# Issuing the second tile's transposing DMAs ahead of a feed-forward piece's load in the first attention

### Which function is being tuned?

```python
x = x + L0_xattn(layernorm(x), ctx)      # softmax((x Wq + bq)(ctx Wk + bk)^T / sqrt(512)) ctx, one head
x = x + L0_ffn(layernorm(x))             # ternary weights w_up (2048 x 512), w_down; relu squared between
x = x + L1_xattn(layernorm(x), ctx)      # 32 heads, 4 key/value heads, over context and tokens
x = x + L1_ffn(layernorm(x))             # base matrix plus 28 low-rank experts, two chosen per token
```

### What does the change do?

In SyncE's program for each batch, `turn_probs(b, 1)`, which issues the two transposing DMAs of the second tile's probabilities, changes places with `ffn_weights(b, 3)`. In batches 0 and 1 the latter is the load of piece 5; in batches 2 and 3 it is the transpose of ternary piece 3 and the load of piece 5. No instruction is added or removed, and no other engine's program is touched.

```diff
--- before.py
+++ after.py
@@ -650,8 +650,8 @@
                 turn_probs(b, 0)
                 ffn_weights(b, 2)
                 key_store(b, 2)
+                turn_probs(b, 1)
                 ffn_weights(b, 3)
-                turn_probs(b, 1)
                 ffn_weights(b, 4)
                 key_store(b, 3)
                 ffn_weights(b, 5)
```

### What does the profiler show before the change?

The page is one execution under the profiler, slowest core; times in us unless marked ns, Lnnn a source line. Parts: engine busy times, 40 slices in busy tenths (PEclk is TensorE's granted clock), DMA queues, the critical chain, the costliest instruction groups (busy, mean ns, idle before and its releaser), DMA issues.

```text
span 2241.4 us, 37514 instructions
## 1 busy us (share of the span) xinstructions
PE 2177.2 (97%) x14722; PEld 1406.7 (63%) x14726; DVE 1742.4 (78%) x2662; ACT 1299.2 (58%) x1939; POOL 508.5 (23%) x865
## 2 busy tenths in 40 slices
PE   6999998999899999999999999999999999999999
PEld 4545453544576767766767676667676767767765
DVE  5555555568788888878888888888888888888986
ACT  3333232316577676666666676666666666666761
POOL 2888898821100000001000000100000010000000
PEclk8999999999999999999999999999999999999999
DMA  9898999857799899999999899999999999999991
GB/s 255 256 227 276 239 280 255 227 138 159 167 171 198 157 197 164 196 206 195 181 163 194 156 198 216 200 169 175 188 162 190 203 211 171 173 181 166 176 170 38
DMA packets 1192098, 428.18 MB, mean 191 GB/s; under 512 B 1143794, under 2 KB 1143794, under 8 KB 1191922
## 3 DMA queue, kind: packets, MB, share of 16 engines
q1 hardware_dynamic: 1178530, 388.03, 87.6%
q0 software_dynamic: 10240, 33.56, 4.6%
q10 hardware_dynamic: 3152, 4.20, 0.5%
HBM read 98.52 MB, written 45.63 MB: 64 GB/s over the span
## 4 chain that ended last, share of the span: by engine, by line
PE 68%; DMA 2%; DVE 2%; ACT 2%; issue 1%; SPq 0%; POOL 0%; ACTq 0%; DVEq 0%
PE ps L61 22%; PE ps L62 22%; PE ps L63 22%; DMA weightsT<-weights 2%; DVE row_max L1689 1%; ACT weights L1587 1%; ACT weights L1593 1%; PE ps L1943 1%; PE ps L1942 1%; SPq L1471 0%; PE ps L1966 0%; DVE row_max L1691 0%; DVE weightsT L1856 0%; PE ps L2037 0%; DVE row_sum L1697 0%
## 5 line engine op out<-in xcount | busy, mean ns | idle before, releaser
L1587 ACT ACTIVATE weights<-ps,row_max 128x1024 f32<-128x1024 f32 (+1 forms) x512 | 525.0, 1030 | 391.5 <-DVE row_max L1691 390.9
L1689 DVE TENSOR_REDUCE row_max<-ps 128x1 f32<-128x1024 f32 (+1 forms) x512 | 551.7, 1119 | 174.3 <-PE ps L63 174.2
L1670 DVE SCALAR_TENSOR_TENSOR weights<-weights,row_sum 128x1857 f16<-128x1857 f32 x256 | 550.9, 2152 | 12.6 <-ACT weights L1593 12.4
L1593 ACT ACTIVATE weights<-weights,row_sum 128x1857 f16<-128x1857 f32 x256 | 473.0, 1848 | 105.2 <-DMA weightsT<-weights 70.5
L62 PE MATMUL ps<-weightsT,values 128*128 128x256 f16 x1792 | 488.6, 273 | 0.0
L63 PE MATMUL ps<-weightsT,values 128*128 128x256 f16 x1792 | 488.6, 273 | 0.0
L61 PE MATMUL ps<-weightsT,values 128*128 128x256 f16 x1792 | 488.5, 273 | 0.0
L61 PE MATMUL ps<-big,qT 128*128 128x512 f16 (+2 forms) x1152 | 408.7, 357 | 13.6 <-ACT weights L1587 12.0
L62 PE MATMUL ps<-big,qT 128*128 128x512 f16 (+2 forms) x1152 | 407.5, 356 | 0.0
L63 PE MATMUL ps<-big,qT 128*128 128x512 f16 (+2 forms) x1152 | 406.2, 355 | 0.0
L1558 POOL COPY weights<-weights 128x63 f16<-128x63 f16 x256 | 60.3, 236 | 1471.6 <-ACT weights L1593 1471.6
(11 more groups left out here) (276 smaller groups left out, 3404.3 us busy)
## 6 DMA issues: line engine op xcount, KB each, us to landing
values<-v_scr SPq DMA_DIRECT2D x16, 832.0 KB, 5.7
k_scr<-k_stage SPq DMA_DIRECT2D x16, 801.0 KB, 6.5
big<-k_scr SPq DMA_DIRECT2D x16, 801.0 KB, 6.1
ctx_raw<-in_ctx_dram SPq DMA_DIRECT2D x12, 1024.0 KB, 12.6
v_scr<-xT SPq DMA_DIRECT2D x12, 1024.0 KB, 5.9
wp_raw<-in_L_xattn_Wq_dram POOLq DMA_DIRECT2D x32, 256.0 KB, 5.4
fp_raw<-in_L_ffn_w_up_dram SPq DMA_DIRECT2D x16, 512.0 KB, 5.6
wq_scr<-wp_spl POOLq DMA_DIRECT2D x32, 256.0 KB, 6.3
```

The costliest lines, as they stand in the source:

```text
L1587: nc.scalar.activation(sc[:, q, o:o + w], scores_half(f), ACT.Exp, bias=mx[:, q, 2:3], scale=1.0 / (SQ * SX), accum_out=rs[:, q, f:f + 1]) ...
L1593: nc.scalar.activation(hl[:, q, 0, 0:NK], sc[:, q, :], ACT.Copy, scale=rs[:, q, 3:4]).then_inc(h_done, 1)
L1670: nc.vector.scalar_tensor_tensor(dst, src, scale, hi, ALU.mult, ALU.subtract).then_inc(done, 1)
L1689: last = nc.vector.reduce_max(mx[:, q, f:f + 1], scores_half(f), AX.X)
```

### What were the times without the change?

| | us |
|---|---|
| median of 3 timed runs | 2246.66 |
| lowest, highest | 2237.16, 2250.07 |
| the profiled execution | 2243.51 |
| its span in the profile | 2241.4 |
| TensorE busy | 2177.2 (97%) |
| VectorE busy | 1742.4 (78%) |
| ScalarE busy | 1299.2 (58%) |
| GpSimd busy | 508.5 (23%) |
| mean granted clock of TensorE | 0.989 |

### What happened to the run time?

The kernel now needs 0.52% less time.

The changed kernel takes 2234.65 us (median of 20 runs, 2224.06 to 2242.77) against 2246.73 us before (20 runs, 2237.16 to 2252.19): 12.1 us less. The ratio is 0.9948 with a 95% interval of 0.9937 to 0.9958. The forecast was 2231, with a sum of 12.7 us. The profiled execution ran 2237.07 us, 6.4 less than that of before (2243.51), so the two traces account for about half of what the medians show. The other half is chance in which executions were profiled: that of before ran 3.2 us under its median, that of the change 2.4 us over.

What follows compares the result with a forecast made beforehand. TensorE, busy nearly throughout, was taken to bound the kernel. Gains at value tile 3 of 3.7 + 4.5 + 1.7 + 2.8 = 12.7 us over batches 0 to 3 gave 2231 us, range 2219 to 2241.

Steps and rivals of the forecast that it cites:

- The removed waits and the clock: Before `attend(b, 1)` in each batch: TensorE's waits for the transposes, 16.6 us, go, and the low clock behind them, 12 us.
- the gross gain of 28.6 us: First attention, four batches: 16.6 us of waits plus 12 us of low clock, if nothing else came late.
- Value tile 3 and piece 7: Value tile 3 waits 2.8 us behind piece 7's load in batch 0; gains 3.7 us in batch 0, 4.5 in batch 1.
- Batch 2: Value tile 3 comes 4.7 us earlier; a 5.3 us wait drops the clock, costing 3.0: gain 1.7 us.
- Batch 3: Piece 6's load comes earlier, shifting what follows by 3.7 us, less 0.9 for piece 7: gain 2.8 us (1.2 to 4).
- GpSimd's work does not move: GpSimd's work still ends at 452.7 us; of its 19.5 us wait for the first token, 5.9 us are left.
- The total: Sum of the four batches' gains, 3.7 + 4.5 + 1.7 + 2.8 = 12.7 us.
- A: Rival: no new wait worth the name at value tile 3; 20 to 26 us gained, near 2221; chance 0.15.
- B: Rival: the new wait drops the clock in every batch; 3.7 us gained, near 2240, no change; chance 0.2.
- C: Rival: as B, with piece 7's load taking 8.3 us or more in all batches; near 2249 to 2255; chance 0.05.
- D: Rival: SyncE reaches the transposes no earlier because an earlier entry holds it; 2243.5 us; chance 0.02.
- The covers: Piece 5's load, now behind the transposes, costs nothing, at most 0.4 us; by the ring-order rule 0.9 us per batch.

Runs made afterwards that it cites:

- the two half changes: Kernel before with the new order in batches 0 and 1 alone (2236.98 us, 0.9965) or in batches 2 and 3 alone (2239.88 us, 0.9967).
- the first three kernels with plain copies: All transposing DMAs made plain copies: order of before (2220.11 us), changed order (2218.36 us), changed order with piece 7 behind value tile 2's low half (2223.23 us).
- less work on GpSimd: Changed kernel without GpSimd's in-place scaling of weight pieces 32 to 63: 2232.0 us, ratio 0.9938 to the kernel before.
- the first half change: Kernel before with the new order in batches 0 and 1 alone, batches 2 and 3 as before: 2236.98 us, ratio 0.9965.

### Why was the prediction right?

**The removed waits and the clock.** Right in all four batches. The pair was issued at 101.41, ready in time, and the clock stood at 1.00 behind it in each batch. VectorE's end and TensorE's need stood 8.3 to 8.4 us apart, not 8.2 to 8.3, which changes nothing. The 16.6 us of waits and the low clock behind them were gone, so the gross gain of 28.6 us was there; what follows is what other limits took of it.

**Value tile 3 and piece 7.** Right in its place, too dear in batches 0 and 1. The new waits were 1.43 and 1.83 us, forecast at 2.8 or more. The term that was mis-sized is the stretch from the load of piece 7 to value tile 3. In batch 0 the load landed in 5.0 us (taken: 5.7), and from piece 7's start on VectorE to value tile 3 it took 124.06 - 120.78 = 3.3 us, not 4.1: VectorE's first operation on the piece needed 0.77 us, where it had needed 1.36 in the earlier trace rows. Batch 0 gave 5.3 us at value tile 3, against 3.7. Up to the scores of batch 2 (288.29, before at 300.00) both had given 11.7 against 8.2.

**Batch 2.** 2.2 us against 1.7 (scores of batch 3 at 403.70 instead of 417.61, 13.9 in all), and the closeness is luck. Value tile 3 gained 2.7 us over the batches ahead of it, not 4.7: the load of piece 7 did not go 2.5 us earlier within the batch but 1.0 later (338.96, 50.7 us behind the scores' start, before 49.6), and landed in 5.2 us instead of 6.2. The wait at value tile 3 was 3.45 us, not 5.3, and the clock did not fall behind it (1.00), which gave back the 3.0 us taken for it. But the first tile's transposes, which nothing had moved, landed late: the first of the pair took 9.1 us where it had taken 4.0, its issue alone 5.8 us. TensorE waited 2.15 us for them, and the clock was low from about 322.2 to 325.8. That was no step of the sum, and what follows in the batch, piece 7's load included, came later by it.

**Batch 3.** Wrong: forecast +2.8 us, in this execution -7.5 (from 13.9 us ahead to 6.4 at the end of the span). The step that failed is "GpSimd's work does not move. It ended at 452.7". It is right that nothing of the change touches it. But its end is no constant: 452.7, 465.4, 475.4 and 460.0 us in the profiles of before, of the change and of the two half changes. The 5.9 us of spare that I counted were less than this spread. Step by step: TensorE was 13.9 us ahead at the scores of batch 3, and VectorE 15.5 us at piece 6 (451.45 for 466.92), so the shift of 3.7 us taken from piece 6's load was 1.6. The wait for GpSimd took 7.1 us, one for piece 7's load 0.5, and the clock behind value tile 3 (0.50 from 469.7 to 472.0) the last 1.4. In the changed kernel's profile GpSimd fell back by some 7 us between its pieces 34 and 41, for the most part in waits for its own stores (4.71 us in one). Such waits came to 15.6 us in the profile of before, 22.4 in that of the change, 32.0 and 21.1 in those of the half changes, but to 5.3 to 6.6 in those of the first three kernels with plain copies, where the pieces ended at 450.4 to 455.1. So the spread goes with the transposing DMAs of the program. By which way they hold up GpSimd's stores was not tested. Where GpSimd was on time, batch 3 gave 4.2 us (less work on GpSimd) and 0.4 us (batches 2 and 3 alone) in one profile each: the forecast 2.8 lies between, but these are single executions.

**The total.** 12.7 us against 12.1 measured. That the two meet is in part luck: step by step the two traces give 11.7 + 2.2 - 7.5 = 6.4 us. Within them there is compensation: batches 0 and 1 gave 3.5 us more than forecast, and batch 3 less. How much batch 3 loses in the average execution is not shown, as each kernel has one trace. The light GpSimd run puts the cap's average price at about 2 us, an estimate inside the noise; the 7.1 us of the profile is then more than the usual price.

**Rivals.** A (no new wait) and B (the clock falls behind each new wait) both failed in batches 0 and 1: the waits came, 1.43 and 1.83 us, and the clock behind them stayed at 1.00. In batch 2 B failed as well, in batch 3 the clock fell behind both waits. C's mechanism, a load of piece 7 that takes far longer, did occur in batch 2 of the first half change (13.8 us), and that execution gained nothing; as the common case it failed. D failed: the queue was free, and the pair went at 101.41.

**The covers.** The load of piece 5 cost nothing in batches 0 to 2 and 0.22 us in batch 3, where VectorE waited for it at 446.78. That was within the 0.4 us given. In batch 0 it went at 106.98 and landed at 111.2, so the 0.9 us that the prediction gave for a load that waits out both transposes did not appear.

### What carries over to other kernels?

When a wait is removed early in a program of repeated batches, add up the shift and hold it against every engine whose work does not shift. An engine that had 19.5 us to spare became the last one after a shift of 15 us, because its own end wandered by more than the rest. In a hand-ordered DMA queue, put first what an engine waits for next, and measure what an issue itself holds the queue for, not only the landing. Find the second limit before removing the first: here piece 7 alone, moved out of the way, made the kernel with plain copies 4.9 us slower, and with GpSimd's order mended as well 4.2 us faster.

### What did the runs show of the hardware?

The lower clock did not follow from the length of a wait. In the half change of batches 2 and 3, batches 0 and 1 still waited, 3.40 and 3.86 us; TensorE's timeline:

```profile
115.01 0.59 PE L61 MATMUL ps<-big,xT 65*128 65x512 f16 x1 [3.40 <-DMA xT<-xT]
...
229.42 0.38 PE L61 MATMUL ps<-big,xT 65*128 65x512 f16 x1 [3.86 <-DMA xT<-xT]
```

and its windows (granted clock third from the end):

```profile
114.90:121.20 6.30, 6.19 (x16) 2.31 (x17) 3.51 (x6) 0.00 (x0) 5.76 (x6) 0.54 1.04 389
...
230.90:234.30 3.40, 3.40 (x11) 1.30 (x10) 2.19 (x2) 0.00 (x0) 3.00 (x3) 0.63 1.02 356
234.30:237.20 2.90, 2.90 (x15) 1.33 (x14) 0.00 (x0) 0.01 (x1) 2.16 (x3) 1.00 1.00 365
```

The shorter wait brought a low clock at once and for over 6 us, behind the longer one TensorE started at full speed, the clock fell later and was back at 1.00 by 234.3. In the changed kernel a wait of 3.45 us (348.25) brought none and one of 2.15 us (320.93) did. Each of the four waits of before cost some 3 us of clock, the waits of 3.86 and 2.15 us some 1.7 us each, the wait of 3.45 us nothing. So the length of one wait is no test of whether, or how dearly, it will be paid.

The issue of a transpose of probabilities held SyncE's queue for 1.4 to 5.8 us in the traces of before and after, that of a plain copy of the same bytes, in the order of before, for 0.5 to 0.6. The landings differed less: 4.9 to 5.4 us for the copies in batch 0, against 5.6 and 6.8. With copies throughout the program ran 27 us faster; no run shows how much of that comes from which transposes.
